# Two more places in PSUM for preparation and routing, one fewer for maxima, and the values' projection at the begin of its own batch

## The chip, the cores and the metric

The kernel runs on one core of one Trainium2 chip. The metric is the device time of one execution in microseconds (us), the median of several runs. PE is TensorE (matrix products), PEld its weight loads, DVE VectorE, ACT ScalarE, POOL GpSimd, SP SyncE, which issues most DMAs here.

## What is computed

Two transformer halves over 16 sequences ("batches") of 512 tokens with 128 features, 16 heads of 8 features. First an attention whose scores are multiplied by a decay table, between two layer norms and a residual; then a causal attention with rotary positions, a root-mean-square norm, and a mixture of 8 experts of which each token takes two. Cut to what matters:

```python
x = x + _layernorm(_L0_attn_ref(_layernorm(x), ...))      # decayed attention, all keys
# _L0_ffn_ref of _layernorm(x):
q = q * cos + _rotate_half(q) * sin                        # rotary positions, k likewise
scores = jnp.einsum('bhqd,bhkd->bhqk', q, k) * scale
scores = jnp.where(causal, -jnp.inf, scores)
out = jnp.einsum('bhqk,bhkd->bhqd', softmax(scores), v) @ wo
h = x + out
topw, topi = top_k(softmax(_rmsnorm(h, g2) @ w_router), 2)  # routing
y = h + sum over the two experts of weight * (silu(h@wg) * (h@wu)) @ wd
```

## The kernel before

`attention_program` runs both attentions as one stream of rounds, one a batch: rounds 0 to 15 do the decayed attention, rounds 16 to 31 the causal one, and `experts_program` follows. `body(b, par, ka, kp, kn)` is round `b`, written once for each engine: `ka` is the kind (DECAYED or CAUSAL) of the batch in hand, `kp` that of the batch before, `kn` that of the next. A round has 4 groups `g` of 4 heads; a group has 16 units `u`, a unit being 128 queries (or keys) of one head. "(1, 14)" is unit 14 of group 1. A batch passes through three rounds: prepared in the one before its own (norm, transposes, projections, splitting into bfloat16 terms, a store to memory and a load back as the stacks `near`), scored in its own, finished in its own and the next.

In each unit PE issues, in this order: what preparation, transposes and routing have at this unit; the product for the maxima (`score_for_max`, L514), whose row maxima DVE takes over a PSUM bank (L967); the product of the scores minus their maximum for a unit two groups back (`score_minus_max`, L537 in the causal half), which ACT exponentiates (L709); and at units 0, 4, 8 and 12 the products with the values (`sum_values`, L555). All engines follow the order in which the code is written, and wait on semaphores. POOL splits the maxima of a group into three bfloat16 terms (`split_maxima`), masks the exponentials (L1097), and from round 18 on (`routed`) scatters the tokens with indirect DMAs (L1135); routing concerns the batch two rounds back.

PSUM has eight banks of 512 float32 columns here: `score_a0`, `score_a1`, `score_b0` and `score_b1` with two each, `heads_sum`, and `bank`. In the causal half the scores minus maximum use the upper halves of `score_b0` and `score_b1` alone; `a_bank` gives the products for the maxima a ring of four: the two `score_a` and the two lower halves. Everything else goes through `bank`, one after the other, by `take_bank(taken, value)`: it waits until the tenant before has been read out and notes whom the next one waits for. In a routed causal round its tenants are: transposes of the maxima (unit 6 of each group, read by ACT into `max_t`, L719), transposes of the heads' sums (unit 10 of each group, L589, read by DVE into `o`), the routing's transposes (0, 8), logits (0, 12) and counts (1, 12); of the next batch the transposed input (1, 1), queries (1, 4), rotated queries (1, 8), keys (1, 14), rotated keys (2, 2) and values (3, 14); of the batch before the transposed heads (2, 14) and the output projection (3, 2).

The next batch's way to the stacks: rotated keys (L617), their product with the sines on DVE, the addition on POOL (L1190), two splits on ACT and DVE, the last term on POOL (`parts`, L1196), SP's stores (L404), SP's load of `near` (L409). The first score of a round waits for that load (`near_loaded`).

## Time and profile before

| | before |
|---|---|
| median of 3 runs | 2690.45 us (2675.63 to 2700.53) |
| profiled execution, its own time | 2697.0 us |
| its span | 2695.2 us |
| PE busy | 2152.2 us (80%) |
| DVE busy | 1808.3 us (67%) |
| ACT busy | 1537.0 us (57%) |
| POOL busy | 1246.0 us (46%) |

Busy shares are means over stages with different limits, so the sections below read the causal half by itself. The granted clock is a share of 2.4 GHz: the chip grants TensorE either 1.0 or 0.5 of it, and a mean between them says how long each was granted. In waits, the engine named first was idle until the one after the arrow was done.

### The profile page before, as it was taken

What the parts mean: (1) busy time and instruction counts of PE and PEld (TensorE: products, weight loads), DVE (VectorE), ACT (ScalarE), POOL (GpSimd) and SP (SyncE); (2) the same over time, 40 slices, a digit from 0 to 9 for tenths busy, and PEclk for the clock granted to TensorE, in tenths of its full rate; (3) what the DMA queues carried; (4) which work ended last, traced back from release to release, by engine and by line L of the source; (5) the groups of instructions that cost most, each with busy time, mean ns of one, the idle gap of its engine ahead of it and who ended that gap; (6) DMA issues with size and microseconds to landing.
All of it is one profiled execution on the core that took longest, in us unless ns stands there. A gap on an engine that the chain in (4) does not pass through costs nothing. (4 is left out here: it accounts for less than half of the span.)

```text
span 2695.2 us, 59972 instructions
## 1 busy us (share of the span) xinstructions
PE 2152.2 (80%) x15467; PEld 888.2 (33%) x15467; DVE 1808.3 (67%) x6242; ACT 1537.0 (57%) x2969; POOL 1246.0 (46%) x2065
## 2 busy tenths in 40 slices
PE   2788878887878888888888888888888886499980
PEld 0233323232323222332222222222222222388870
DVE  3787778787777777767666666666665662466647
ACT  1577777677777777766554454545444553244433
POOL 1354444454444444444444444444443443255557
PEclk9999999899999999998877777778777886699995
DMA  4444444444444434423323222223222221543216
GB/s 121 100 108 108 108 109 108 104 108 110 108 109 105 108 97 109 97 66 72 72 73 73 71 68 61 67 60 77 63 59 70 72 56 33 190 144 116 76 47 187
DMA packets 247281, 248.69 MB, mean 92 GB/s; under 512 B 22487, under 2 KB 217001, under 8 KB 246761
## 3 DMA queue, kind: packets, MB, share of 16 engines
q1 hardware_dynamic: 237832, 225.91, 32.8%
q0 software_dynamic: 9088, 18.89, 2.3%
q8 instruction: 114, 1.87, 0.3%
q14 instruction: 247, 2.02, 0.3%
HBM read 131.07 MB, written 115.20 MB: 91 GB/s over the span
## 5 line engine op out<-in xcount | busy, mean ns | idle before, releaser
L709 ACT ACTIVATE probs<-score_b 128x640 f32<-128x640 f32 (+4 forms) x2048 | 1119.0, 569 | 779.8 <-PE score_b L537 484.8
L967 DVE CUSTOM_DVE_ANT_0 junk<-score_a,decay 128x512 bf16<-128x512 f32 x1024 | 683.7, 686 | 241.6 <-PE score_a L514 206.0
L514 PE MATMUL score_a<-near 48*128 48x512 bf16 x1552 | 631.4, 420 | 210.9 <-DVE maxima L967 155.4
L555 PE MATMUL heads_sum<-probs,values 128*9 128x256 f32 (+3 forms) x6144 | 581.7, 485 | 0.1
L537 PE MATMUL score_b<-near 51*128 51x512 bf16 x1024 | 424.4, 459 | 46.9 <-ACT probs L709 42.3
L514 PEld LDWEIGHTS score_a<-near 48*128 48x128 bf16 x1552 | 146.6, 95 | 791.5 <-DVE maxima L967 568.8
L967 DVE CUSTOM_DVE_ANT_0 junk<-score_a,causal 128x128 bf16<-128x128 f32 (+3 forms) x528 | 255.1, 488 | 209.7 <-PE score_a L514 187.7
L1097 POOL TENSOR_SCALAR_AFFINE_SELECT probs<-probs 128x512 f32<-128x512 f32 x256 | 163.2, 637 | 451.6 <-ACT probs L709 451.3
L1090 POOL TENSOR_SCALAR_AFFINE_SELECT probs<-probs 128x512 f32<-128x512 f32 x256 | 176.7, 690 | 380.8 <-ACT probs L709 380.7
L967 DVE CUSTOM_DVE_ANT_0 junk<-score_b,causal 128x128 bf16<-128x128 f32 x496 | 236.8, 487 | 123.0 <-PE score_b L514 119.1
L531 PE MATMUL score_b<-near 51*128 51x128 bf16 (+3 forms) x1024 | 307.2, 309 | 1.9 <-DMA far<-split_terms 0.6
L533 PE MATMUL score_b<-far 51*128 51x512 bf16 (+3 forms) x1024 | 296.7, 304 | 0.0
L1790 POOL DMA_INDIRECT returned_rows<-y_out,rows x156 | 153.2, 982 | 153.4 <-DVE y_out L1697 116.1
L555 PEld LDWEIGHTS heads_sum<-probs,values 128*9 128x9 f32 x6144 | 119.9, 91 | 238.0 <-issue 221.9
L514 PE MATMUL score_b<-near 48*128 48x512 bf16 x496 | 183.8, 450 | 0.2 <-DVE maxima L967 0.2
L967 DVE DVE_READ_ACCUMULATOR2_ANT maxima<- 128x1 f32 x2048 | 168.9, 82 | 0.0
L1092 POOL TENSOR_SCALAR_AFFINE_SELECT probs<-probs 128x512 f32<-128x512 f32 x256 | 162.4, 635 | 0.0
L1522 ACT ACTIVATE gated<-gate_ps 128x512 f32<-128x512 f32 x117 | 69.7, 596 | 156.2 <-PE gate_ps L1452 155.1
L1135 POOL DMA_INDIRECT gathered_rows<-att_picked,att_target x120 | 128.8, 1073 | 31.7 <-issue 31.4
L537 PEld LDWEIGHTS score_b<-near 51*128 51x128 bf16 x1024 | 83.2, 96 | 179.3 <-ACT probs L709 145.3
L1196 POOL TENSOR_TENSOR parts<-scaled,parts 128x512 bf16<-128x512 f32 x96 | 111.0, 1156 | 31.9 <-ACT parts L759 31.0
L1464 PEld LDWEIGHTS down_ps<-w_down,hidden 128*128 128x128 f32 x936 | 110.3, 192 | 3.0
(245 smaller groups left out, 3055.1 us busy)
## 6 DMA issues: line engine op xcount, KB each, us to landing
near<-split_terms SPq DMA_DIRECT2D x128, 384.0 KB
split_terms<-parts SPq DMA_DIRECT2D x96, 384.0 KB
split_terms<-parts SPq DMA_DIRECT2D x96, 256.0 KB
far<-split_terms SPq DMA_DIRECT2D x256, 96.0 KB, 2.5
split_terms<-parts SPq DMA_DIRECT2D x96, 128.0 KB
rows<-gathered_rows SPq DMA_DIRECT2D x39, 264.0 KB, 2.7
x_in<-in_x SPq DMA_DIRECT2D x32, 256.0 KB, 3.1
rows<-returned_rows SPq DMA_DIRECT2D x32, 256.0 KB, 3.5
```

Source lines behind the costliest of these rows:

```text
L514: nc.tensor.matmul(ps[:, 0:keys], head_rows(par, Q_UP, h, TERM_ROWS)[:, P * qt:P * (qt + 1)], head_rows(par, K_DOWN, h, TERM_ROWS)[:, 0:ke ...
L531: nc.tensor.matmul(ps[:, SEQ - cut:SEQ], head_rows(par, K_DOWN, h, ROWS)[:, keys], head_rows(par, Q_UP, h, ROWS)[:, 0:cut], start=True, st ...
L533: nc.tensor.matmul(ps[:, SEQ:2 * SEQ - P * kt], head_rows(par, K_UP, h, ROWS)[:, keys], head_rows(par, Q_DOWN, h, ROWS)[:, P * kt:SEQ], st ...
L537: nc.tensor.matmul(ps[:, SEQ:2 * SEQ], head_rows(par, K_DOWN, h, ROWS)[:, keys], head_rows(par, Q_UP, h, ROWS)[:, :], start=True, stop=True)\
L555: last = nc.tensor.matmul(heads_sum[32 * j:32 * j + HD + 1, first:end], values[par][:, kt, HEADS_PER_GROUP * g + j, :], probs[:, slot, at: ...
L709: nc.scalar.activation(probs[:, u, 0:wide], score_b[u % 2][:, first:first + wide], ACT.Exp).then_inc(b_exped, 1)
L967: nc.vector.tensor_tensor_reduce(out=junk[:, u % 4, 0:keys], in0=ps[:, 0:keys], in1=table, scale=1.0, scalar=NEG, op0=op, op1=ALU.max, acc ...
L1090: nc.gpsimd.affine_select(out=low, in_=low, compare_op=ALU.is_ge, fill=0.0, base=0, pattern=[[0, HEADS_PER_GROUP], [-1, P]], channel_multi ...
L1092: nc.gpsimd.affine_select(out=high, in_=high, compare_op=ALU.is_ge, fill=0.0, base=-1, pattern=[[0, HEADS_PER_GROUP], [1, P]], channel_mul ...
L1097: nc.gpsimd.affine_select(out=diag, in_=diag, compare_op=ALU.is_ge, fill=0.0, base=0, pattern=[[0, HEADS_PER_GROUP], [1, P]], channel_mult ...
L1135: nc.gpsimd.indirect_dma_start(t["gathered"], bass.IndirectOffsetOnAxis(ap=target[par][:, k, qt:qt + 1], axis=0), picked[par][k][:, qt, :] ...
L1790: nc.gpsimd.indirect_dma_start(t["returned"], bass.IndirectOffsetOnAxis(ap=rows[i % 8][:, c, TOKEN_AT:TOKEN_AT + 1].bitcast(U32), axis=0), ...
```

## The change

In rounds whose batch before is causal (17 to 32), routing and preparation get a bank of their own, the lower half of `score_b1` (`route_bank`, `prep_bank`), with its own chain of tenants (`take_prep`, and `take(route_free, ...)`; both names are one list). `bank` keeps the transposes of maxima and heads' sums, the transposed heads and the output projection. The ring of the maxima's products has three banks from the middle of round 16 on: the two `score_a` and the lower half of `score_b0`, with a fixed choice at the borders of rounds. Places move: transposes of the maxima from unit 6 to 8, of the heads' sums from 10 to 11, keys from (1, 14) to (1, 15), rotated keys from (2, 2) to (2, 3), counts from (1, 12) to (1, 11). The values of a causal batch are projected at (0, 0) of its own round, in front of its first score, no more at (3, 14) of the round before.

```diff
+
+
+def max_turn(kind, kp):
+
+    return 8 if kp == CAUSAL else MAX_TURN_AT[kind]
...
         def a_bank(b, g, u, ka, kp):
 
 
+            i = UNITS * g + u
+            banks = score_a + [score_b[0][:, 0:SEQ]]
             if ka == DECAYED or (kp == DECAYED and g < 2):
                 return score_a[u % 2], 2
-            first = kp == DECAYED and g == 2 and u < 2
-            return (score_a + [s[:, 0:SEQ] for s in score_b])[u % 4], 2 if first else 4
-
+            if kp == DECAYED and i in (32, 33, 34):
+                return banks[(1, 0, 1)[i - 32]], (1, 3, 2)[i - 32]
+            if i in (0, 1, 2, 63):
+                return banks[(0, 1, 2, 1)[i % 60]], (4, 2, 4, 2)[i % 60]
+            return banks[i % 3], 3
+
+        route_bank = score_b[1][:, 0:SEQ]
+        prep_bank = route_bank
+
+        def prepared_in(kp):
+
+            return prep_bank if kp == CAUSAL else bank
...
-        logits = bank[:, 0:QT * EXPERTS].rearrange("p (t e) -> p t e", t=QT)
-        place_ps, total_ps = logits, bank[:, QT * EXPERTS:(QT + 1) * EXPERTS]
+        logits = route_bank[:, 0:QT * EXPERTS].rearrange("p (t e) -> p t e", t=QT)
+        place_ps, total_ps = logits, route_bank[:, QT * EXPERTS:(QT + 1) * EXPERTS]
...
+                if kp == CAUSAL:
+                    free = [(ot_taken, 4 * b - 3)]
+                prep = prepared_in(kp)
+                prep_free = route_free = [(krot_taken, b - decayed + 1) if ka else (numbered, 4 * (b - 2 - decayed) - 2)]
...
+                def take(home, taken, value):
+                    for used in home:
+                        wait(pe, *used)
+                    home[:] = [(taken, value)]
 
                 def take_bank(taken, value):
-                    wait(pe, *free[0])
-                    free[0] = (taken, value)
+                    take(free, taken, value)
+
+                def take_prep(taken, value):
+                    take(prep_free if kp == CAUSAL else free, taken, value)
...
-                        if maxed and u == MAX_TURN_AT[maxed[3]]:
+                        if (g, u) == (0, 0) and ka and kp == CAUSAL:
+                            take_prep(v_taken, b + 1)
+                            for kt in range(QT):
+                                last = nc.tensor.matmul(prep[:, P * kt:P * (kt + 1)], x_t[:, P * kt:P * (kt + 1)],
+                                                        wv[CAUSAL][:, :], start=True, stop=True)
+                            last.then_inc(v_made, 1)
+                        if maxed and u == max_turn(maxed[3], kp):
                             s = GROUPS * maxed[0] + maxed[1]
                             take_bank(maxt_taken, s + 1)
...
-                        if u == 10 and before:
+                        if u == (11 if kp == CAUSAL else 10) and before:
...
-                        if (g, u) == (1, 14) and kn:
-                            take_bank(k_taken, p + 1)
-                            nc.tensor.matmul(bank[:, :], wk[kn][:, :], x_t[:, :], start=True, stop=True)\
+                        if (g, u) == ((1, 15) if kp == CAUSAL else (1, 14)) and kn:
+                            take_prep(k_taken, p + 1)
+                            nc.tensor.matmul(prep[:, :], wk[kn][:, :], x_t[:, :], start=True, stop=True)\
                               .then_inc(k_made, 1)
-                        if (g, u) == (2, 2) and kn == CAUSAL:
-                            take_bank(krot_taken, p - decayed + 1)
-                            nc.tensor.matmul(bank[:, :], wk_rot[:, :, :].rearrange("p h d -> p (h d)"), x_t[:, :],
+                        if (g, u) == ((2, 3) if kp == CAUSAL else (2, 2)) and kn == CAUSAL:
+                            take_prep(krot_taken, p - decayed + 1)
...
-                        if (g, u) == (3, 14) and kn:
-                            take_bank(v_taken, p + 1)
+                        if (g, u) == (3, 14) and kn and ka != CAUSAL:
+                            take_prep(v_taken, p + 1)
...
                             if (g, u) == (0, 8):
-                                take_bank(ht_taken, c + 1)
+                                take(route_free, ht_taken, c + 1)
...
                             if (g, u) == (0, 12):
-                                take_bank(e_in_ready, c + 1)
+                                take(route_free, e_in_ready, c + 1)
...
-                            if (g, u) == (1, 12):
-                                take_bank(numbered, 4 * c + 2)
+                            if (g, u) == (1, 11):
+                                take(route_free, numbered, 4 * c + 2)
```

DVE, ACT and POOL follow with the places of the readers (`u == (11 if kp == CAUSAL else 10)`, `(1, 15)`, `(2, 3)`, and `(2, 4)` for POOL's addition) and with `prep` in the place of `bank`; the steps of `route_tokens` on DVE stay at their units. In these rounds ACT reads the values at (0, 0) after the first exponential:

```diff
+                        if (g, u) == (0, 0) and ka and kp == CAUSAL:
+                            act.wait_ge(v_made, b + 1)
+                            wait(act, pv_done, 16 * (b - 1))
+                            nc.scalar.activation(values[par][:, :, :, 0:HD],
+                                                 prep[:, :].rearrange("p (t h d) -> p t h d", t=QT, h=HEADS),
+                                                 ACT.Copy).then_inc(v_taken, 1)
```

The order of PE's products where the terms of the prediction rest, before and after; in these rows `score_a0` to `score_b1` written from two `near` stacks are scores, those of L514 (after: L530) for the maxima and those of L537 (after: L553) minus the maximum, L555 (after: L571) the products with the values.

PE in round 18 around (0, 12), `att_router` being the router's logits and `heads_t` the heads' sums; before:

```order
L514 MATMUL score_a1<-near0 128x512
L537 MATMUL score_b1<-near1 128x512
L589 MATMUL bank<-ident,heads_t 128x128 x4
L514 MATMUL score_b0<-near0 128x512
L537 MATMUL score_b0<-near1 128x512
L514 MATMUL score_b1<-near0 128x512
L537 MATMUL score_b1<-near1 128x512
L652 MATMUL bank<-att_router,att_h_t 128x8 x4
L514 MATMUL score_a0<-near0 128x512
```

after:

```order
L530 MATMUL score_a1<-near0 128x512
L553 MATMUL score_b0<-near1 128x512
L622 MATMUL bank<-ident,heads_t 128x128 x4
L530 MATMUL score_b0<-near0 128x512
L553 MATMUL score_b1<-near1 128x512
L685 MATMUL score_b1<-att_router,att_h_t 128x8 x4
L530 MATMUL score_a0<-near0 128x512
L553 MATMUL score_b0<-near1 128x512
```

The logits leave `bank`, where the heads' transposes stand before them, for `score_b1`; the heads' transposes come one unit later, and the maxima's products go round three banks.

PE in round 18 from the counts (`att_chosen`) to the keys' projection (`wk_f`); before, from the last counts on:

```order
L660 MATMUL bank<-att_chosen,att_earlier_bf 128x8
L663 MATMUL bank<-att_chosen,att_ones_bf 128x8 x4
L514 MATMUL score_a0<-near0 128x512
L537 MATMUL score_b0<-near1 128x512
L555 MATMUL heads_sum<-probs,values1 9x384 x4
L514 MATMUL score_a1<-near0 128x512
L537 MATMUL score_b1<-near1 128x512
L613 MATMUL bank<-x_t,wk_f 128x512
L514 MATMUL score_b0<-near0 128x512
L537 MATMUL score_b0<-near1 128x512
```

after:

```order
L693 MATMUL score_b1<-att_chosen,att_earlier_bf 128x8
L696 MATMUL score_b1<-att_chosen,att_ones_bf 128x8 x4
L530 MATMUL score_a0<-near0 128x512
L553 MATMUL score_b1<-near1 128x512
L530 MATMUL score_a1<-near0 128x512
L553 MATMUL score_b0<-near1 128x512
L571 MATMUL heads_sum<-probs,values1 9x384 x4
L530 MATMUL score_b0<-near0 128x512
L553 MATMUL score_b1<-near1 128x512
L530 MATMUL score_a0<-near0 128x512
L553 MATMUL score_b0<-near1 128x512
L646 MATMUL score_b1<-x_t,wk_f 128x512
```

Between the last count and the keys' projection there were two units of scores, now there are four; both share one bank with each other, as before, but not with the other transposes.

PE at the border of rounds 18 and 19, `wv_f` being the values' projection; before:

```order
L555 MATMUL heads_sum<-probs,values0 9x384 x4
L514 MATMUL score_a1<-near0 128x512
L537 MATMUL score_b1<-near0 128x512
L636 MATMUL bank<-wv_f,x_t 128x128 x4
L514 MATMUL score_b0<-near0 128x512
L537 MATMUL score_b0<-near0 128x512
L514 MATMUL score_b1<-near0 128x512
L537 MATMUL score_b1<-near0 128x512
L156 UNCONDITIONAL_BRANCH
L156 ISA
L512 ISA
L514 MATMUL score_a0<-near1 128x512
```

after:

```order
L530 MATMUL score_b0<-near0 128x512
L553 MATMUL score_b0<-near0 128x512
L530 MATMUL score_a1<-near0 128x512
L553 MATMUL score_b1<-near0 128x512
L161 UNCONDITIONAL_BRANCH
L161 ISA
L605 MATMUL score_b1<-wv_f,x_t 128x128 x4
L93 ISA
L528 ISA
L530 MATMUL score_a0<-near1 128x512
```

The projection leaves unit 14 of the last group and stands in front of the next round's first score, whose own waits (L93 and L528) come after it.

## Rows read from the trace of the kernel before

**Rows 1.** The page, part 2: granted clock in 40 slices, tenths.
```profile
PEclk9999999899999999998877777778777886699995
```

**Rows 2.** Timeline of PE, first scores of rounds 18, 25, 31: start, length, wait.
```profile
1264.97 0.37 PE L514 MATMUL score_a<-near 48*128 48x512 bf16 x1 [2.04 <-DMA near<-split_terms]
...
1756.77 0.39 PE L514 MATMUL score_a<-near 48*128 48x512 bf16 x1 [1.15 <-DMA near<-split_terms]
...
2177.88 0.37 PE L514 MATMUL score_a<-near 48*128 48x512 bf16 x1 [2.57 <-DMA near<-split_terms]
```

**Rows 3.** Stretches: length, busy PE, PEld, DVE, ACT, POOL, then clock, DMA.
```profile
1265.00:2177.90 912.90, 768.14 (x4499) 244.20 (x4499) 587.38 (x2483) 455.02 (x1105) 420.32 (x713) 0.78 0.29 69
...
1213.50:1265.00 51.50, 45.82 (x321) 14.93 (x321) 39.36 (x171) 32.50 (x79) 23.25 (x47) 1.00 0.40 90
...
1213.50:1224.00 10.50, 10.00 (x73) 2.98 (x73) 7.88 (x42) 6.91 (x17) 5.48 (x12) 1.00 0.16 46
...
1238.70:1250.50 11.80, 11.17 (x81) 3.42 (x78) 9.40 (x38) 8.72 (x22) 7.07 (x12) 1.00 0.24 88
...
1265.00:1285.00 20.00, 18.07 (x86) 5.88 (x86) 9.74 (x44) 9.09 (x22) 5.13 (x9) 0.51 0.03 8
...
1687.80:1705.50 17.70, 13.79 (x87) 4.29 (x84) 10.67 (x48) 9.84 (x25) 7.34 (x14) 0.81 0.05 17
...
1705.50:1726.80 21.30, 15.68 (x99) 4.55 (x96) 14.02 (x62) 8.66 (x22) 5.27 (x10) 0.82 0.09 26
...
1726.80:1743.10 16.30, 16.23 (x81) 4.33 (x78) 10.75 (x40) 8.89 (x22) 11.16 (x18) 0.60 0.22 79
...
2177.90:2195.00 17.10, 14.96 (x84) 4.98 (x85) 7.44 (x32) 8.88 (x22) 3.26 (x9) 0.66 0.03 8
```

**Rows 4.** Waits in 1265 to 2177.9: us in total, times, longest us.
```profile
PE bank L613 <- DVE expert_base L916: 24.0, 13, 1.9
...
PE bank L652 <- DVE o L1015: 16.8, 13, 1.3
...
PE bank L660 <- DVE o L1015: 14.0, 13, 1.1
...
PE bank L645 <- ACT max_t L719: 11.0, 13, 1.0
...
PE bank L609 <- ACT max_t L719: 10.8, 13, 0.9
...
PE bank L580 <- DVE scaled L1027: 9.2, 13, 1.1
```

**Rows 5.** Groups by line, same stretch: busy us, mean ns, idle before.
```profile
L514 PE MATMUL score_a<-near 48*128 48x512 bf16 x417 | 195.5, 469 | 11.9 <-DMA near<-split_terms 11.9
...
L652 PE MATMUL bank<-att_router,att_h_t 128*128 128x8 f32 x104 | 16.2, 282 | 16.8 <-DVE o L1015 16.8
...
L636 PE MATMUL bank<-wv_f,x_t 128*128 128x128 f32 x104 | 15.1, 288 | 0.0
...
L645 PE MATMUL bank<-ident,att_picked 128*128 128x128 f32 x52 | 12.4, 381 | 11.0 <-ACT max_t L719 11.0
...
L660 PE MATMUL bank<-att_chosen,att_earlier_bf 128*128 128x8 bf16 x52 | 5.3, 170 | 14.0 <-DVE o L1015 14.0
```

**Rows 6.** Timeline of POOL, rounds 17 (first row) and 24: start, length.
```profile
1247.69 1.16 POOL L1196 TENSOR_TENSOR parts<-scaled,parts 128x512 bf16<-128x512 f32 x1 [1.29 <-ACT parts L759]
...
1733.01 0.64 POOL L1097 TENSOR_SCALAR_AFFINE_SELECT probs<-probs 128x512 f32<-128x512 f32 x1 [1.67 <-ACT probs L709]
...
1736.27 1.28 POOL L1190 TENSOR_TENSOR scaled<-scaled 128x512 f32<-128x512 f32 x1
...
1739.90 1.15 POOL L1196 TENSOR_TENSOR parts<-scaled,parts 128x512 bf16<-128x512 f32 x1
```

**Rows 7.** Waits in round 17, 1213.5 to 1265.
```profile
PEld score_a L514 <- DVE maxima L967: 11.3, 16, 2.5
```

More of the change, by code:

```diff
@@ L734, in body @@
                                 wait(act, logits_made, c)
-                                nc.scalar.activation(h_t[:, :], bank[:, :], ACT.Copy, scale=g2[:, 0:1]).then_inc(ht_taken, 1)
+                                nc.scalar.activation(h_t[:, :], route_bank[:, :], ACT.Copy, scale=g2[:, 0:1]).then_inc(ht_taken, 1)
                             if (g, u) == (0, 15):
@@ L760, in body @@
                                       .then_inc(part1_ready, 1)
-                        if (g, u) == (3, 14) and kn:
+                        if (g, u) == (3, 14) and kn and ka != CAUSAL:
                             act.wait_ge(v_made, p + 1)
@@ L1004, in body @@
                                 last.then_inc(xn_ready, 1)
-                        if u == 10 and before:
+                        if u == (11 if kp == CAUSAL else 10) and before:
                             s = GROUPS * before[0] + before[1]
@@ L1187, in body @@
                               .then_inc(scaled_ready, 1)
-                        if (g, u) == (2, 3) and kn == CAUSAL:
+                        if (g, u) == ((2, 4) if kp == CAUSAL else (2, 3)) and kn == CAUSAL:
                             wait_apart(pool, pool_passed, krot_taken, p - decayed + 1)
```

47 lines of the change are left out of this document (25 added, 22 removed).

## The prediction

> **What bounds the kernel now.** I read the page first: a granted TensorE clock near full speed in the first half and at six to eight tenths in slices 21 to 35 [rows 1]. Then the table by stretches. The thirteen causal rounds 18 to 30 lie between the first score of round 18 at 1264.97 and that of round 31 at 2177.88 [rows 2]: 912.9 us, 70.2 us a round, at a mean clock of 0.78 [rows 3]. Round 17, which does the same attention but routes no tokens, takes 51.5 us at a clock of 1.00. So the question is where 18.7 us a round go.
>
> Three places. **Waits for the shared bank.** In these thirteen rounds PE stands idle in front of the products that need `bank`: 24.0 us in front of the key projection (DVE has still to add `expert_base` from the same bank), 16.8 us in front of the router's logits and 14.0 us in front of the counts (both for DVE's `o`, the normalised heads), 11.0 us in front of the routing transposes and 10.8 us in front of the rotated queries (both for ACT's `max_t`), 9.2 us in front of the maxima transposes (for the rotated keys on DVE) [rows 4]. That is 85.8 us, 6.6 a round. **The routing's own products**: 12.4 us for the transposes, 16.2 for the logits and 5.3 for the costliest of three forms of counting [rows 5]; (12.4 + 16.2)/13 = 2.2 us a round, and for the counts at most 3 x 5.3/13 = 1.2, so 2.2 to 3.4 us at the mixed clock. I take 2.5 at full clock. **The clock**: PE is busy 768.14/13 = 59.1 us a round against 45.82 in round 17; less some 3 for routing, about 10 us are the same products at the low level (1.2 instead of 2.4 GHz).
>
> The low level follows on waits: round 18 begins after 2.04 us without PE [rows 2] and its first group then runs 20.00 us at 0.51; round 24's third group runs 16.30 us at 0.60, where round 17's same group takes 11.80 at 1.00 [rows 3]. Low clock thus lengthens a group by a factor of 1.38, which is 28% of the time spent in it.
>
> **What ends a round.** The rows of first scores say it: all three wait for the near stacks of the next batch [rows 2]. That chain starts at POOL's last `parts` of the round. In round 24 `parts` ends at 1739.90 + 1.15 = 1741.05 and the next round's first score stands at 1756.77, 15.7 us later; in round 17 from 1248.85 to 1264.97, 16.1 us [rows 2, 6]. These 16 us are stores, the load and its landing; the change touches none of them. So a round lasts at least as long as the way to `parts`, plus 15.9.
>
> **The change, part by part**, for a routed round.
>
> *Routing and preparation leave `bank`* (they go to the low half of `score_b1`). The waits for ACT's `max_t` and DVE's `o` fall away, since no product of the other chain stands in that bank: 16.8 + 14.0 + 11.0 + 10.8 = 52.6 us in thirteen rounds, 4.0 a round, and the 9.2 us (0.7) for the rotated keys too. The key projection still shares its bank with the counts. Counts move one unit forward, the projection one back; DVE's work between them stays where it is, in unit 13. The wait of 24.0/13 = 1.85 us shrinks by about two units of score products, which at full clock are some 0.6 us each (51.5 us over 64 units is 0.8 with all else in it); I leave 0.8 us.
>
> *Maxima transposes at unit 8, heads' transposes at 11.* POOL's split of the maxima has two more units to finish. What is late next would be the maxima's rows, loaded after the transposes and needed at the next group's first unit: eight units, some 6 us, remain for a load that before had ten. Nothing.
>
> *Ring of three instead of four.* PE may run three tiles ahead of DVE. In round 17 the weight loads of the scores wait 11.3 us for maxima in 16 places [rows 7]; much of it is hidden behind products already queued. No row shows a ring of three. From below it costs nothing, because in the thirteen rounds PE's own idle time in front of the scores in `score_a` is 11.9 us and all of it for the near stacks [rows 5]; from above, all of round 17's 11.3 us once more. I take 1.0 us a round, near the lower end, because in the routed rounds it is PE that is late.
>
> *Values' projection in front of the first scores.* 15.1/13 = 1.2 us a round for it [rows 5], 1.0 at full clock. In front of the first score PE waits for the near stacks anyway (1.15 to 2.57 us in the three rounds shown [rows 2]), so the product is covered there, and 1.0 us leaves the last group. Where that cover is gone it costs its 1.0 us. ACT's copy of it now follows the first exponential; PE needs the second next exponential only, so I count nothing. No DMA is moved and SP's order is the same.
>
> **The sum.** Third group's start in round 17: 1238.7 - 1213.5 = 25.2 us [rows 3]. For a routed round add 2.5 (routing products), 0.8 (the rest of the key's wait) and 1.0 (ring), take off 0.8 (10.8/13, `max_t` in front of the rotated queries, which a round without routing has in its code too): 28.7. From there to the end of `parts`: in round 17 from 1238.7 to 1248.85, 10.2 us. In routed rounds POOL has names and an indirect DMA between the mask (ends 1733.01 + 0.64 = 1733.65) and the rotated keys' addition (1736.27), 2.6 us more [rows 6]: 10.2 + 2.6 = 12.8. With 15.9 of stores and loads: 57.4 us. PE would be done after 28.7 + 11.8 + 11.5 = 52.0 (the last group of round 17, 51.5 - 25.2 - 11.8 = 14.5, less 2.0 of waiting and 1.0 of projection). So it has some 5 us in front of each round's first score, 1 of them filled by the projection, and the low clock will follow. I price that by round 24's first group, 17.70 us at 0.81, that is 6.7 us at the low level: 28% of it, 1.9 us. **59.3 us a round.** Thirteen rounds give 13 x (70.2 - 59.3) = 142 us. Round 31 still routes: its first group, 17.10 us at 0.66 [rows 3], should come to 10.5 + 1.8: 5 us. Rounds up to 17, and the experts, keep their time. Sum: 147 us off the profiled execution's 2697.0 us, 2550; the median of the three runs shown is 6.5 us below that execution, so **2543 us**.
>
> **Rivals.** *The waits at the round's begin keep the clock low* (0.22). If the idle time in front of each round put the first two groups wholly at the low level, they would lose 0.38 x 28.7 = 10.9 us instead of 1.9 and a round would take 68.3; I take the middle, 63.8 us, 13 x 6.4 + 3 = 86 us, so 2604. For it: round 18, after its 2.04 us of idling, stayed low for its whole first group. Against it: that group was also full of bank waits. The Trainium skill has this as a rule: "TensorE: Matmul & The Clock Gate", "A second HAM failure mode: psum-queue depth-cycling", says that a PE that idles briefly between groups of products as they go round the PSUM banks falls back and forth between its two clocks. The mean clock of 0.78 here agrees with that rule.
>
> *The clock stays up and the wait at the begin shrinks* (0.12). Then a routed round is round 17 plus 2.5: 54 us, 13 x 16.2 + 5 = 216, so 2474. Against it: the 15.9 us of transfers.
>
> *The bank was not what they wait for* (0.06): counts and keys only move, DVE's 14.02 us of work in round 24's second group [rows 3] set the pace, waits turn into waits for DVE and the rounds keep their 70 us: 2690.
>
> *The ring of three makes it slower* (0.05). If DVE's lumps (the rotations, the routing steps) drain three tiles each time, PE waits in front of every group's scores. It decides when the new waits exceed the 6.6 us a round that go. Round 17's 11.3 us paid openly, at the factor 1.38 because the clock falls too, is 15.6; less 6.6, 9.0 a round, 117 us more: 2807. Against it: PE, not DVE, is the busier engine in every group of [rows 3]. The Trainium skill speaks for this rival in "Perfetto Trace Analysis", "Matmuls": independent groups of products should rotate through different PSUM banks so that their evacuation overlaps the next products. By that rule the scores lose a bank, and routing and preparation gain one.
>
> **Numbers.** Forecast 0.55, rivals 0.22, 0.12, 0.06, 0.05 in their order. The range from 2470 to 2620 holds the first three and leaves out the last two and some tails. A measurement of this kernel tells about 1% from no change (its three runs, 2675.63 to 2700.53, lie within 0.9%): faster by more 0.89, within 0.06, slower 0.05.
>
> **What would show it.** Right: rounds of 55 to 61 us; no PE idle in front of logits, counts, routing transposes and rotated queries; under 1 us a round in front of the key projection; the first score of each round waiting for the near stacks, 15 to 17 us after the last `parts`; a mean clock of 0.85 to 0.95. Wrong: PE idle in front of scores put down to DVE's maxima at more than 2 us a round (the ring), a mean clock still near 0.78 with the bank waits gone (the clock rival), or `parts` ending later than 44 us after the round's begin (POOL is the bound).

## The result and the profile after

The changed kernel takes 2572.45 us (median of 4 runs, 2570.62 to 2578.99) against 2691.59 us of the kernel before in the same comparison: a ratio of 0.9568, with a 95% interval from 0.952 to 0.9616. The ratio takes undisturbed runs alone, so it can differ a little from that of two medians. It is faster, as forecast, but less so: 2543 us had been said, and the time lies inside the range from 2470 to 2620. The profiled execution takes 2570.62 us of its own against 2697.0 before, 126.4 us less.

The page of the changed kernel: its span, the busy time of each engine, and the granted clock in forty slices:

```profile
span 2568.8 us, 59990 instructions
...
PE 2079.7 (81%) x15467; PEld 877.3 (34%) x15467; DVE 1803.2 (70%) x6242; ACT 1533.3 (60%) x2969; POOL 1246.3 (49%) x2065
...
PEclk9999999999999999999898888888888896799995
```

DVE, ACT and POOL are as busy as before within 5.1 us; PE is busy 72.5 us less with the same number of products, and slices 21 to 33 stand at eight to nine tenths of the clock where they stood at seven to eight [rows 1].

The table by stretches answers to [rows 3] (length, busy PE, PEld, DVE, ACT, POOL, clock, DMA share, GB/s): rounds 18 to 30, round 17, the four groups of round 24, and the first 56.5 us of round 31.

```profile
1262.20:2068.50 806.30, 707.12 (x4498) 234.86 (x4498) 583.85 (x2483) 453.42 (x1105) 420.06 (x713) 0.86 0.33 78
1210.10:1262.20 52.10, 47.83 (x321) 15.33 (x321) 38.65 (x169) 32.19 (x79) 23.08 (x48) 0.93 0.37 85
1633.30:1647.60 14.30, 13.47 (x86) 4.67 (x85) 9.21 (x44) 9.46 (x24) 6.26 (x12) 0.81 0.02 6
1647.60:1664.70 17.10, 14.24 (x98) 4.47 (x98) 14.69 (x61) 9.03 (x22) 5.28 (x10) 0.94 0.11 32
1664.70:1680.00 15.30, 13.33 (x81) 3.90 (x77) 10.03 (x38) 8.04 (x19) 11.15 (x18) 0.84 0.29 103
1680.00:1695.10 15.10, 13.35 (x92) 4.91 (x89) 11.00 (x49) 8.41 (x21) 9.34 (x15) 0.89 0.93 172
2068.50:2125.00 56.50, 52.51 (x374) 17.39 (x374) 36.81 (x171) 39.20 (x98) 27.49 (x55) 0.91 0.08 23
```

A routed round takes 806.3/13 = 62.0 us in place of 70.2. PE's idle time falls from (912.9 - 768.14)/13 = 11.1 to (806.3 - 707.12)/13 = 7.6 us a round, its busy time from 59.1 to 54.4 with the clock from 0.78 to 0.86. So 3.5 of the 8.2 us are waits and 4.7 are the clock. Round 17, which does not route, keeps its time (52.1 us, 51.5 before).

Where PE still waits in rounds 18 to 30 (us in total, times, longest), and two waits of other engines that stand behind it:

```profile
PE score_b L553 <- ACT probs L743: 35.9, 39, 2.2
DVE scaled L1087 <- ACT parts L795: 33.2, 13, 2.9
ACT parts L795 <- POOL scaled L1231: 32.0, 13, 2.8
PE score_b L646 <- DVE expert_base L956: 29.8, 13, 2.5
PE score_a L530 <- DVE maxima L1008: 21.9, 26, 1.6
...
PE score_a L530 <- DMA near<-split_terms: 3.6, 4, 1.0
```

Five of the six bank waits of [rows 4] have no row any more; the sixth, in front of the keys' projection, has grown from 24.0 to 29.8 us. The wait for exponentials is as long in total as in the kernel before, where it came more often:

```profile
PE score_b L537 <- ACT probs L709: 35.9, 74, 2.3
```

It has moved: 24.0 us of it are now one place, once a round, the score minus maximum at (2, 10), where it was 7.9 us before; the expectation for GpSimd's addition calls this place (2, 11). The wait for maxima is new: [rows 5] had the first scores' idle time all for the near stacks. 19.0 of its 21.9 us stand at unit (3, 15), where the fixed choice at the border of rounds gives tile 63 a ring of two banks. The near stacks themselves, 11.9 us before, are waited for by 3.6 us only.

In front of the first score of round 25 (timeline of PE: start, length; L605 is the values' projection):

```profile
1694.00 1.16 PE L605 MATMUL score_b<-wv_f,x_t 128*128 128x128 f32 x8
1695.08 0.39 PE L530 MATMUL score_a<-near 48*128 48x512 bf16 x1
```

No wait stands in front of either. The stacks' last row landed 1.80 us ahead of that score, and 0.67 us ahead on the mean of 13 rounds, by the DMA's semaphore events in the trace; before it was 0.27 us.

### The profile page after: what moved, and what is told of

Read it like the earlier page. It is cut to its first block and busy times, and to the rows that moved or that the text cites. A ratio compares the mean times of both kernels' runs of the same rounds, so it can differ in the third digit from the quotient of the medians.

```text
span 2568.8 us, 59990 instructions
## 1 busy us (share of the span) xinstructions
PE 2079.7 (81%) x15467; PEld 877.3 (34%) x15467; DVE 1803.2 (70%) x6242; ACT 1533.3 (60%) x2969; POOL 1246.3 (49%) x2065
## 5 line engine op out<-in xcount | busy, mean ns | idle before, releaser
L530 PE MATMUL score_a<-near 48*128 48x512 bf16 x1723 | 671.1, 412 | 228.6 <-DVE maxima L1008 187.3
L571 PE MATMUL heads_sum<-probs,values 128*9 128x256 f32 (+3 forms) x6144 | 557.4, 468 | 0.5 <-POOL probs L1138 0.5
L1008 DVE CUSTOM_DVE_ANT_0 junk<-score_a,causal 128x256 bf16<-128x256 f32 (+3 forms) x699 | 333.0, 484 | 162.8 <-PE score_a L530 130.5
L553 PE MATMUL score_b<-near 51*128 51x512 bf16 x1024 | 395.5, 430 | 43.2 <-ACT probs L743 40.8
L530 PEld LDWEIGHTS score_a<-near 48*128 48x128 bf16 x1723 | 156.9, 95 | 785.0 <-DVE maxima L1008 628.6
L1008 DVE CUSTOM_DVE_ANT_0 junk<-score_b,causal 128x384 bf16<-128x384 f32 (+3 forms) x325 | 158.5, 488 | 62.2 <-PE score_b L530 60.0
L571 PEld LDWEIGHTS heads_sum<-probs,values 128*9 128x9 f32 x6144 | 119.0, 91 | 240.0 <-issue 219.2
L530 PE MATMUL score_b<-near 48*128 48x512 bf16 x325 | 138.1, 425 | 0.4 <-DVE maxima L1008 0.3
L553 PEld LDWEIGHTS score_b<-near 51*128 51x128 bf16 x1024 | 81.2, 95 | 148.6 <-ACT probs L743 126.1
L1237 POOL TENSOR_TENSOR parts<-scaled,parts 128x512 bf16<-128x512 f32 x96 | 110.8, 1155 | 33.0 <-ACT parts L799 31.4
```

The costliest lines, as they stand in the source:

```text
L530: nc.tensor.matmul(ps[:, 0:keys], head_rows(par, Q_UP, h, TERM_ROWS)[:, P * qt:P * (qt + 1)], head_rows(par, K_DOWN, h, TERM_ROWS)[:, 0:ke ...
L553: nc.tensor.matmul(ps[:, SEQ:2 * SEQ], head_rows(par, K_DOWN, h, ROWS)[:, keys], head_rows(par, Q_UP, h, ROWS)[:, :], start=True, stop=True)\
L571: last = nc.tensor.matmul(heads_sum[32 * j:32 * j + HD + 1, first:end], values[par][:, kt, HEADS_PER_GROUP * g + j, :], probs[:, slot, at: ...
L1008: nc.vector.tensor_tensor_reduce(out=junk[:, u % 4, 0:keys], in0=ps[:, 0:keys], in1=table, scale=1.0, scalar=NEG, op0=op, op1=ALU.max, acc ...
```

## Experiments

The question was which term kept the round at 62.0 us instead of 59.3. The first four kernels each alter one place; what they showed led to the other eight. For each I read the mean of rounds 18 to 30 from the trace: when group 2 begins after the round's first score, when the keys' last `parts` end after that, how long it is from there to the next first score, and the sum.

| kernel | median, us | ratio to before (95%) | group 2 begins | to end of `parts` | to next first score | round |
|---|---|---|---|---|---|---|
| before | 2691.59 | 1 | 40.3 | 13.7 | 16.2 | 70.2 |
| changed | 2572.45 | 0.9568 (0.952 to 0.9616) | 32.1 | 12.9 | 17.0 | 62.0 |
| border | 2565.79 | 0.9533 (0.9501 to 0.9566) | 31.4 | 13.3 | 16.4 | 61.1 |
| keys | 2543.33 | 0.9449 (0.9419 to 0.948) | 29.3 | 13.2 | 17.0 | 59.5 |
| addition | 2563.48 | 0.9535 (0.9495 to 0.9575) | 32.2 | 12.6 | 16.5 | 61.2 |
| values undone | 2560.32 | 0.9514 (0.9483 to 0.9544) | 32.0 | 12.9 | 16.1 | 60.9 |
| three edits | 2535.99 | 0.942 (0.9377 to 0.9464) | 29.7 | 12.6 | 16.6 | 58.9 |
| four edits: and scatters | 2498.32 | 0.9266 (0.9227 to 0.9304) | 28.6 | 10.6 | 16.9 | 56.1 |
| scatters alone | 2540.56 | 0.944 (0.94 to 0.9479) | 31.0 | 10.5 | 16.7 | 58.2 |
| four edits, values undone | 2502.25 | 0.9292 (0.9254 to 0.933) | 29.1 | 10.6 | 16.5 | 56.2 |
| four edits, other slots | 2519.63 | 0.9359 (0.9321 to 0.9397) | 29.7 | 10.7 | 16.0 | 56.5 |
| those slots, early split | 2526.27 | 0.9409 (0.9371 to 0.9446) | 29.3 | 10.9 | 17.8 | 57.9 |
| ring of three alone | 2711.52 | 1.0056 (1.0018 to 1.0095) | 41.0 | 14.1 | 16.5 | 71.7 |
| places undone | 2575.34 | 0.9556 (0.9521 to 0.9592) | 29.7 | 13.7 | 18.4 | 61.8 |

One caution for "scatters alone": its profiled execution, 2518.29 us, is 22 us shorter than its median, so its row shows a shorter round than most of its runs had.

### Four single edits

**The border.** A plain turn of the three banks to the end of the round.

```diff
-            if i in (0, 1, 2, 63):
-                return banks[(0, 1, 2, 1)[i % 60]], (4, 2, 4, 2)[i % 60]
+            if i == 48:
+                return route_bank, 4
+            if i > 48:
+                return banks[(i - 1) % 3], 4 if i < 52 else 3
```

> One part is altered: tile 48 of a round (unit (3,0)) takes the low half of score_b1, which is the route bank, so that the three maxima banks are walked in a plain turn to the border of rounds, and tile 63 no longer has a ring of only two. Theory: in the changed kernel the first scores of unit (3,15) wait 1.5 us a round for the maximum that stands two tiles back (19.0 us in 13 rounds), and the clock that is low at the begin of the next round (10.2 us of group 0, of which about 28% is lost, 2.9 us) follows from it. Then a round gets 4.4 us shorter, 13 of them give 57 us, and the time is about 2518 us, with the granted clock of group 0 above 0.85. Rival: VectorE is that late at the border whatever the ring is, and the wait moves to the next tiles or to the near stack's arrival; then at most 1.5 us a round is gained, and the time is 2552 us or more.

The rival held: 2565.79 us, 7 less, which is no difference that the two intervals (0.9501 to 0.9566, 0.952 to 0.9616) tell apart. Of the 19.0 us of waiting 11.2 are left. The first group comes up to the full clock in some rounds only: those of rounds 24, 25, 26 and 28, by stretches,

```profile
1628.30:1640.60 12.30, 11.39 (x85) 4.30 (x84) 9.61 (x46) 9.13 (x24) 6.80 (x13) 1.00 0.05 15
1687.10:1705.30 18.20, 15.20 (x84) 4.85 (x84) 9.59 (x46) 9.50 (x24) 6.81 (x13) 0.72 0.08 26
1751.30:1766.90 15.60, 15.29 (x86) 4.84 (x85) 9.79 (x46) 9.61 (x24) 6.64 (x13) 0.67 0.04 13
1877.50:1889.90 12.40, 11.44 (x85) 4.28 (x84) 9.62 (x46) 9.18 (x24) 6.76 (x13) 1.00 0.07 22
```

show the same products in 12.3 us at 1.00 and in 18.2 us at 0.72. PE falls back and forth between its two levels from round to round. The Trainium skill describes this in "TensorE: Matmul & The Clock Gate", "A second HAM failure mode: psum-queue depth-cycling": frequent short idling between groups of products that go round PSUM banks makes the clock oscillate. The four rows agree with the oscillation, 1.00, 0.72, 0.67 and 1.00 in groups with the same products; why one round falls and the next does not, they do not show.

**The keys.** The projection goes to the other bank, where nothing of the counts stands, and DVE reads it there.

```diff
-                            take_prep(k_taken, p + 1)
-                            nc.tensor.matmul(prep[:, :], wk[kn][:, :], x_t[:, :], start=True, stop=True)\
+                            take_bank(k_taken, p + 1)
+                            nc.tensor.matmul(bank[:, :], wk[kn][:, :], x_t[:, :], start=True, stop=True)\
```

> One part is altered: the keys' projection at (1,15) writes the other bank, that of heads, logits and outputs, in place of the prep bank, which VectorE's expert_base still reads then. Theory: the wait of 2.3 us a round in front of the keys' projection (29.8 us in 13 rounds) goes, with about 1 us of low clock behind it: 3.2 us a round, 42 us in all, about 2530 us. Rival: VectorE, busy 14.7 of the 17.1 us of group 1 in round 24, is the pace of that stretch; TensorE then waits at the next scores for a maximum in place of the keys, and at most 10 us go: 2562 us or more.

2543.33 us, 29 less: nearer to the theory than to the rival. The stretch, round 24's second group in it, and the largest of PE's remaining waits:

```profile
1263.50:2037.20 773.70, 687.10 (x4498) 238.16 (x4499) 578.37 (x2483) 451.65 (x1105) 418.14 (x709) 0.89 0.34 81
...
1635.40:1649.40 14.00, 13.40 (x96) 4.45 (x96) 13.17 (x55) 8.45 (x21) 5.28 (x10) 1.00 0.13 40
...
PE score_b L553 <- ACT probs L743: 42.0, 43, 2.3
PE score_a L530 <- DVE maxima L1008: 33.1, 51, 1.6
```

The row for the keys is gone, the second group takes 14.0 us at the full clock in place of 17.1 at 0.94, and group 2 begins 2.8 us earlier. Part of the price comes back: the scores wait 33.1 us for maxima in place of 21.9, the 11.2 more standing at the begin of group 2. That DVE is late there was right in the rival; that it takes the whole gain was not.

**GpSimd's addition.** It stands ahead of the first scatter, no more at (2, 4) behind it.

```diff
+                        if (g, u) == (2, 3) and kn == CAUSAL and kp == CAUSAL:
+                            wait_apart(pool, pool_passed, krot_taken, p - decayed + 1)
+                            nc.gpsimd.tensor_tensor(scaled[:, 1, :], scaled[:, 1, :], scaled[:, 3, :], ALU.add)\
+                              .then_inc(scaled_ready, 1)
                         if routed(b, kp) and g > 1 and u % 4 == 3:
```

> One part is altered: in group 2 of a round GpSimd's addition of the rotated keys stands in front of the first scatter in place of behind it. Theory: the exponentials of (2,11) are late because ScalarE's splits of the keys at (2,7) and (2,9) wait for that addition (32.0 us in 13 rounds), and TensorE's scores wait 24.0 us for the exponentials; without them 1.85 us a round and some 1 us of low clock go, 2.8 us a round, 36 us, about 2536 us, and the parts are ready about 2 us earlier. Rival: the scatter that now stands behind the addition delays the output of the round, or VectorE's own lag takes the place of the wait: within 10 us of 2572 us.

2563.48 us, 9 less with overlapping intervals: the rival's number. The wait was the right one, all the same; PE's waits are now

```profile
PE score_a L530 <- DMA near<-split_terms: 35.0, 14, 4.3
PE score_b L646 <- DVE expert_base L956: 29.8, 13, 2.5
PE score_a L530 <- DVE maxima L1008: 22.2, 26, 1.6
PE score_b L553 <- ACT probs L743: 7.7, 22, 0.8
```

The 24.0 us at (2, 10) are gone, and 35.0 us in front of the first scores have come, which wait for the near stacks. Those did not come earlier, and POOL's queue in round 24 says why:

```profile
1670.57 1.27 POOL L1196 TENSOR_TENSOR scaled<-scaled 128x512 f32<-128x512 f32 x1
...
1673.33 1.15 POOL L1176 DMA_INDIRECT gathered_rows<-att_picked,att_target  x1 [0.78 <-ACT probs L743]
...
1675.31 0.98 POOL L1176 DMA_INDIRECT gathered_rows<-att_picked,att_target  x1 [0.17 <-ACT probs L743]
1676.32 1.17 POOL L1241 TENSOR_TENSOR parts<-scaled,parts 128x512 bf16<-128x512 f32 x1
```

The addition has left the two scatters behind it, but `parts` has not: they follow the second one at once. They end 1676.32 + 1.17 - 1632.0 = 45.5 us after the round's begin, in the changed kernel 43.8; on the mean of the rounds it is 44.8 beside 45.1. I had expected them about 2 us earlier.

**The values.** The projection is back at (3, 14) of the round before, with ACT's copy and the tenants' order that go with it.

```diff
-                        if (g, u) == (3, 14) and kn and ka != CAUSAL:
+                        if (g, u) == (3, 14) and kn:
                             take_prep(v_taken, p + 1)
...
-                        if (g, u) == (0, 0) and ka and kp == CAUSAL:
-                            take_prep(v_taken, b + 1)
```

> One part is undone: the values' projection of a causal batch stands at (3,14) of the batch before again, in place of the begin of its own batch; the banks and all other places stay as changed. Theory (the forecast's term): in front of the first scores it fills time in which TensorE would wait for the near stack, so that undoing it costs about 1.0 us in each of 13 rounds: about 2585 us. Rival: TensorE now waits only 3.6 us in 13 rounds for the near stack, so that the projection in front of the first scores covers nothing; undoing it is neutral or gains up to the 0.6 us a round that it takes: 2564 to 2574 us.

2560.32 us: not the 2585 of the forecast's term, and 12 less than the changed kernel, though the two intervals still touch (0.9544 and 0.952). In the trace the thirteen rounds take 791.50 us in place of 806.3, PE's idle time at (3, 15) falls from 19.0 to 4.0 us, since the projection fills it, and the way from `parts` to the first score is 16.1 us, 0.9 shorter. In front of the first scores it was no longer covered: PE had hardly a wait left there.

### The chain behind them

The column "to next first score" hardly moves whatever wait is removed. So the theory became: a round is the time to group 2, POOL's queue to `parts`, and some 16 us of stores, load and landing. More kernels tested it.

What in this column stays the same is the way from `parts` to the landing of the stacks' last row: 15.7 to 16.8 us on the mean in all fourteen kernels. The rest of it, from the landing to the first score, is PE's own lateness. Where it is 0.05 us in nearly every round, the chain sets the round (in "addition" and "three edits"); where it is longer, PE does: 0.67 us in the changed kernel, 2.7 us with the places undone.

The edits of border, keys and addition together:

> Three edits together: the plain turn of banks at the border of rounds, the keys' projection in the other bank, GpSimd's addition ahead of the first scatter. Theory, new after the single edits: a round is set by one chain, from the begin of group 2 over the keys' last parts (12.9 us later in the changed kernel, 12.6 with the early addition) and their way through memory into the near stacks to the next first scores (16.1 to 17.0 us in all five kernels, whichever wait was removed); only what lies ahead of group 2 shortens it. Then group 2 begins at about 29 us as with the keys' edit, a round takes 29 + 12.6 + 16.4 = 58.0 us in place of 62.0, 13 rounds give 52 us: about 2520 us, with TensorE waiting for the near stacks by 2 us a round or more. Rival: the three waits stand by themselves and their prices add, 4.4, 3.2 and 2.8 us a round: about 2440 us.

2535.99 us, nearer to the theory's 2520 than to the sum, 2440. The first scores now wait in every round,

```profile
PE score_a L532 <- DMA near<-split_terms: 45.7, 13, 4.5
```

and follow the stacks' last row by 0.05 us in twelve of thirteen rounds.

**Scatters behind the parts**, on top of the three edits:

```diff
+SCATTER_AT = [(2, 11), (2, 13), (2, 15), (3, 3), (3, 5), (3, 7), (3, 11), (3, 15)]
...
-                        if routed(b, kp) and g > 1 and u % 4 == 3:
-                            scatter(b - 2 - decayed, par, 4 * (g - 2) + u // 4)
+                        if routed(b, kp) and (g, u) in SCATTER_AT:
+                            scatter(b - 2 - decayed, par, SCATTER_AT.index((g, u)))
```

> The kernel of the three edits, and the eight scatters of a round moved behind the keys' last parts on GpSimd: from units 3, 7, 11, 15 of groups 2 and 3 to units 11, 13, 15 of group 2 and 3, 5, 7, 11, 15 of group 3. Theory of the chain: the names and two scatters, about 1.0 us each, no longer stand ahead of the parts in GpSimd's queue, so the parts end some 10.3 us after the begin of group 2 in place of 12.6; the way to the first scores stays 16.4 us; a round takes 2.3 us less than with the three edits, 30 us in all: about 2490 us. Rival: the parts wait for ScalarE's and VectorE's splits rather than for GpSimd, or the scatters' transfers now fall into the near stacks' and lengthen the 16.4 us by as much: within 10 us of the kernel of the three edits.

2498.32 us, 38 less than with the three edits and 74 less than the changed kernel: the theory held, and this is the fastest kernel of the study. POOL in round 24, then the stretch and PE's waits:

```profile
1636.26 1.27 POOL L1199 TENSOR_TENSOR scaled<-scaled 128x512 f32<-128x512 f32 x1
...
1640.00 1.16 POOL L1244 TENSOR_TENSOR parts<-scaled,parts 128x512 bf16<-128x512 f32 x1 [1.71 <-ACT parts L802]
...
1643.25 1.09 POOL L1179 DMA_INDIRECT gathered_rows<-att_picked,att_target  x1 [0.78 <-issue]
```

```profile
1268.20:1997.70 729.50, 665.96 (x4498) 231.79 (x4498) 578.68 (x2483) 451.94 (x1105) 411.55 (x712) 0.92 0.36 86
...
PE bank L616 <- POOL max_parts L1161: 12.5, 13, 1.0
...
PE score_a L533 <- DMA near<-split_terms: 1.5, 1, 1.5
```

`parts` now waits 1.71 us for ACT instead of standing behind scatters, and ends 10.6 us after the begin of group 2 in place of 12.6. The wait for the near stacks falls from 45.7 to 1.5 us, and the mean clock of the rounds' first groups rises from 0.65 to 0.84; the stacks land 1.06 us ahead of the first score, so PE's own pace sets the round again. The way from `parts` to the landing did not grow by the two more scatters that now issue behind `parts`: 15.9 us, 16.6 with the three edits.

The scatters' edit on the changed kernel, without the other three:

> The changed kernel with one edit: the eight scatters of a round stand behind the keys' last parts on GpSimd (units 11, 13, 15 of group 2, then 3, 5, 7, 11, 15 of group 3). Theory of the chain: the parts end 10.6 us after the begin of group 2 as in the kernel with all four edits, in place of 12.9; group 2 begins at 32.1 us as now, and the way to the next first scores is 16.7 us: 59.4 us a round in place of 62.0, 34 us in all, about 2538 us. The early addition alone, which took away the same wait for the exponentials, gave 9 us, because the parts stayed where they were. Rival: TensorE's own waits at the keys and at the border of rounds set the round, so that earlier parts only make the near stacks wait: 2560 us or more.

2540.56 us, as the theory said (2538) and not the rival (2560). The early addition removed the same wait for exponentials and gave 9 us; moving what stands ahead of `parts` gave 32.

The kernel of the four edits with the values' projection undone, by the diff shown above:

> The kernel of the four edits (2498.3 us) with the values' projection of a causal batch back at (3,14) of the batch before. Theory: undone in the changed kernel it gave 12 us because at (3,14) it fills the border's wait for the maxima (19.0 us in 13 rounds went), which the plain turn of banks has cut to 8.4 us; and in front of the first scores it delays them by its own 0.6 us when the near stacks are there. So it gives 0 to 8 us here: 2490 to 2500 us. Rival (the forecast's term): in front of the first scores it lies in time in which TensorE waits for the near stacks, and taking it away loses 10 us or more: 2508 us or more.

2502.25 us beside 2498.32 with overlapping intervals: no difference, just outside what the theory allowed and not the rival's 2508. Where the values are projected is worth nothing that these runs can tell.

The same with other slots, behind POOL's chain on the maxima of group 2:

```diff
-SCATTER_AT = [(2, 11), (2, 13), (2, 15), (3, 3), (3, 5), (3, 7), (3, 11), (3, 15)]
+SCATTER_AT = [(2, 11), (3, 1), (3, 3), (3, 5), (3, 7), (3, 9), (3, 11), (3, 15)]
```

> The kernel of the four edits with the second and third scatters moved on from (2,13) and (2,15) to (3,1) and (3,3), the others to (3,5), (3,7), (3,9) (from (3,3), (3,5), (3,7)); first and last two stay. Theory: in the kernel of the four edits the two scatters stand ahead of GpSimd's chain on group 2's maxima, and the transposes of the maxima in group 3 wait 12.5 us in 13 rounds for it, with a clock of 0.7 to 0.9 in group 3; behind the chain they cost nothing: 1 to 2 us a round, 13 to 26 us, 2472 to 2485 us. Rival: the near stacks, on which the round depends, come no earlier (16.9 us from the parts to the next first scores in that kernel, its shortest 16.1), so the time saved is waited at the first scores: within 8 us of 2498 us.

2519.63 us, 21 more: neither. The 12.5 us for the maxima's transposes are gone, and in their place stands

```profile
PE score_a L533 <- DMA near<-split_terms: 14.7, 11, 2.0
```

so the mechanism is the rival's, but not its number. The profiled execution (2511.67 us) is 10 us longer than that of the kernel with the first slots (2501.29), 4.5 of them in rounds 18 to 30; what the other runs lost beyond that stays open.

In these slots, the split of the keys two units earlier:

```diff
-SPLIT_AT = {DECAYED: [(1, 6), (1, 9), (2, 2), (2, 6)], CAUSAL: [(1, 12), (2, 7)]}
+SPLIT_AT = {DECAYED: [(1, 6), (1, 9), (2, 2), (2, 6)], CAUSAL: [(1, 12), (2, 5)]}
```

> The kernel of the moved slots (2519.6 us) with the keys' split two units earlier: ScalarE's and VectorE's steps at (2,5), (2,6), (2,7) and GpSimd's parts at (2,8) in place of (2,7) to (2,10). Theory of the chain: in that kernel the first scores of a round follow the last row of the near stacks within 0.05 us in 11 of 13 rounds, and TensorE waits 16.7 us for them; two units are 1.4 us, so the parts end about 9.2 us after the begin of group 2 in place of 10.7, and the round follows by up to 1.3 us until TensorE itself is the bound: 10 to 17 us, 2503 to 2510 us. Rival: the parts wait in GpSimd's queue behind the addition and the mask and come no earlier, or the splits on ScalarE push the exponentials back and TensorE waits for those: within 6 us of 2519.6 us, or more.

2526.27 us, 6.7 more: the rival. `parts` come no earlier (10.9 us after group 2's begin), and ACT's splits push the exponentials back:

```profile
PE score_b L556 <- ACT probs L746: 42.5, 49, 2.0
```

against 15.8 us with the later split.

### The banks and the places

Ring of three alone: the kernel before, with the three banks for maxima only.

```diff
-            first = kp == DECAYED and g == 2 and u < 2
-            return (score_a + [s[:, 0:SEQ] for s in score_b])[u % 4], 2 if first else 4
+            i = UNITS * g + u
+            banks = score_a + [score_b[0][:, 0:SEQ]]
+            if kp == DECAYED and i in (32, 33, 34):
+                return banks[(1, 0, 1)[i - 32]], (1, 3, 2)[i - 32]
+            if i in (0, 1, 2, 63):
+                return banks[(0, 1, 2, 1)[i % 60]], (4, 2, 4, 2)[i % 60]
+            return banks[i % 3], 3
```

> The kernel before with one part of the change: the maxima's products go round three banks as in the changed kernel, the low half of score_b1 stays unused, every other product stays in the one bank, at the old places. Theory: the fourth bank of the ring is worth little, since round 16, which the change gives three banks without giving its products a second one, grew only from 61.7 to 64.2 us; a routed round would lose 0 to 2.5 us, 0 to 33 us in all: 2692 to 2725 us. Rival (the slower case of the forecast): VectorE's lag shows in every group, 9 us a round, 117 us in all: 2810 us.

2711.52 us, a ratio of 1.0056 (1.0018 to 1.0095): the theory's range. The stretch and the bank waits that stayed:

```profile
1272.80:2204.20 931.40, 800.86 (x4499) 254.36 (x4499) 587.70 (x2482) 455.82 (x1105) 418.21 (x713) 0.75 0.28 67
...
PE bank L618 <- DVE expert_base L921: 24.0, 13, 1.9
PE bank L657 <- DVE o L1020: 17.1, 13, 1.3
PE bank L665 <- DVE o L1020: 14.0, 13, 1.1
```

In the trace the ring costs (931.40 - 912.9)/13 = 1.4 us a round. That execution, 2719.71 us, is one of the longer of ten; by the ratio it is 0.0056 x 2691.59 = 15 us, 1.2 us a round if all of it falls into the thirteen.

Places undone: the changed kernel with only its banks and the values' new place; maxima's chain, heads' transposes, keys, rotated keys, counts and the addition back at their units (`max_turn` to `MAX_TURN_AT[kind]`, 11 to 10, (1, 15) to (1, 14), (2, 3) to (2, 2), (1, 11) to (1, 12), (2, 4) to (2, 3)).

> The changed kernel with its banks and its values' projection, but with the other moved places put back: the maxima's chain at unit 8 or 6 as before, the heads' transposes at unit 10, the keys' projection at (1,14), its rotated twin at (2,2), the counts at (1,12), GpSimd's addition at (2,3). Theory: the new banks alone bring nearly all of the gain, so that the time is within 15 us of 2572 us. Rival: with the prep bank shared with counts and logits, the places matter: the keys' projection one unit earlier waits 0.5 to 1 us longer for VectorE's counts, and the heads and maxima meet in their bank; 20 to 50 us are lost: 2592 to 2622 us.

2575.34 us: the moved places together are worth nothing that can be measured. They shift time within the round: with them undone group 2 begins 2.5 us earlier and the rest takes 2.2 us longer. The keys' wait is nearly the same:

```profile
PE score_b L646 <- DVE expert_base L956: 28.3, 13, 2.3
```

From the ring alone to this kernel it is (1.0056 - 0.9556) x 2691.59 = 135 us: that is the second bank, with the values' place in it. The Trainium skill asks in "Perfetto Trace Analysis", "Matmul Optimizations", that all eight PSUM banks be used. The two runs agree: the ring alone leaves the low half of `score_b1` empty in the routed rounds and is slower than the kernel before, and giving that half to preparation and routing brings the whole gain. The kernel before uses all eight too, so what the change gains over it comes from which products share a bank.

## Why the prediction was right, and where it missed

*Leaving `bank`.* Right: the waits of [rows 4] in front of logits, counts, routing transposes, rotated queries and maxima's transposes went, and 135 us hang on the second bank.

*The chain that ends a round.* Near as a sum, wrong as the bound. 28.7 us to group 2 and 1.9 for the clock, 12.8 to `parts`, 15.9 to the first score had been said, 59.3 in all. Measured: 32.1, 12.9 and 17.0, that is 62.0. The 2.7 us of difference are 1.5 + 0.1 + 1.1. But PE was to be done some 5 us before the stacks and to wait for them in each round; in the changed kernel they landed first in most rounds, 0.67 us ahead on the mean. From the begin of group 2 PE takes 29.9 us to the next first score, not 11.8 + 11.5 and 1.0 for the projection, which is 24.3. In this stretch lie the 24.0 us in front of (2, 10), which the forecast had no term for and which are 11.1 us with the places undone, the 19.0 us at (3, 15), and a clock of 0.81 in the third groups. That PE's path came out about as long as the chain's, so that the chain's sum still gave a near number, is luck.

*The key projection*: the term that was mis-sized. "I leave 0.8 us" was 29.8/13 = 2.3 us; the excess is the 1.5 us by which group 2 begins late. I had let the wait shrink by the two units that counts and keys were moved apart, as if only the distance counted. On the mean of the rounds PE takes 1.8 us from the last count to the keys, with four units between them, where it took 2.0 us for two units before; DVE's `expert_base` ends 4.1 us after the last count, 3.8 before. DVE is busy 14.69 of the 17.1 us of round 24's second group. Two units less of distance, in the kernel with the places undone, left 28.3 us. With the keys in the other bank a round takes 59.5 us and the kernel 2543 us. That this is the time forecast for the change itself is chance: it is 29.3 + 13.2 + 17.0, where 30.6 + 12.8 + 15.9 had been said.

*The values' projection in front of the first scores*: a miss that follows from the bound. "The product is covered there" supposed some 5 us of waiting for the near stacks; there were 3.6 us in thirteen rounds, because PE was as late as they were. In the trace undoing it shortened the way to the first score by 0.9 of the 1.1 us too many. The expected wait did show, 35.0 and 45.7 us, once other waits of PE were removed.

*The ring of three.* 1.0 us a round was taken, 1.2 to 1.4 was measured with the ring alone: close. That its fixed choice leaves two banks at the border (19.0 us at (3, 15)) I had not seen.

*The clock.* 0.86 within the 0.85 to 0.95 said, against 0.78. The group that was priced does pay, the first of a round: 15.8 us at 0.70 on the mean of the thirteen rounds, where 0.81 had been supposed. The third pays too, 15.7 us at 0.81, and that was not priced. The rival of 63.8 us a round was nearer to 62.0 in its number, but what it supposed, both first groups wholly low, did not happen: the second groups stand at 0.98 on the mean.

*Round 31.* 5 us were expected for its first group. From its first score to the end of the last sums over values, which reaches into round 32, it took 88.6 us before and 72.9 after, 15.7 less; from there to the experts' first product 64.9 us in both. So of the 147 us forecast, the thirteen rounds gave 106.6 instead of 142, round 31 gave 10.7 more than its 5, and some 4 came elsewhere: 126.4.

*`parts` later than 44 us* was named as a sign of being wrong, with POOL as the bound. They end at 45.1 us on the mean. POOL did not make them late, for the 12.9 us from the begin of group 2 are as forecast; group 2 began late. POOL's queue was still a piece of the chain that could be shortened: 2 us of two scatters, 38 us of the kernel once the three other edits were in.

## What to carry to other kernels

When one shared buffer is split, price each remaining tenant by when its reader is done, not by how many steps lie between: the reader does not move with the writer, and the wait can grow. A wait that is removed and brings little (24.0 us gone, 9 us gained at most) points to a second chain that ends at the same time; look for a sum that stays constant over several edits, here 16 us from `parts` to the landing of the stacks, and shorten the queue in front of it. Issues that nobody needs soon, such as scatters, belong behind the instruction on the same queue for which a whole round waits.

## What was not expected of the hardware

The same group of products alternated between 12.3 us at a clock of 1.00 and 18.2 us at 0.72 from one round to the next, in one execution with the border's wait cut from 19.0 to 11.2 us. In the fastest kernel all eight scatters issue behind `parts`, two more than with the three edits, and the near stacks' way from `parts` to their landing did not get longer: 15.9 us, against 16.6.
